# A quantised feed-forward block: layer norm in token layout by one product per tile, and the bias as a product of one row

### What is the reference?

```python
x = x + jnp.tanh(g_ffn[1]) * _L1_ffn_ref(_layernorm(x, axis=-1), w1, b1, w2, b2)

def rmsnorm(x):
    return x * jax.lax.rsqrt(jnp.mean(x * x, axis=-1, keepdims=True) + EPS)

def act_quant(x):
    scale = 127.0 / jnp.clip(jnp.max(jnp.abs(x), axis=-1, keepdims=True), 1e-05)
    q = jnp.clip(jnp.round(x * scale), -128.0, 127.0) / scale
    return x + jax.lax.stop_gradient(q - x)
...
def bitlinear(x, w, b):
    xq = act_quant(rmsnorm(x))
    wq = weight_quant(w)
    return jnp.einsum('bsd,fd->bsf', xq, wq) + b
h = bitlinear(x, w1, b1)
h = jax.nn.gelu(h, approximate=False)
return bitlinear(h, w2, b2)
```

### Which lines change?

The layer norm in front of the block goes. `f1_pe` multiplies each tile of `x` with the centring matrix, the tile being the stationary operand, so that the product is centred and has tokens on the partitions. ScalarE squares from PSUM (two chunks tile by tile with the sum, two whole), VectorE takes the maxima from PSUM. The layer norm's factor of each token is then computed in the small 128x16 arrays, by a logarithm and two exponentials, ahead of a second logarithm and exponential for the block's own norm. VectorE quantises from PSUM. The scales that multiply the bias are turned into rows by 16 products of 32 columns, four partition groups apart, and copied by ScalarE; the bias is then a product of one row of scales with one row of the bias, issued two tiles at a time in two row groups. GpSimd no longer spreads these scales, and adds the output bias to `x` behind the last quantisation. Later layer norms have their counts lowered by one block.

```diff
-        UP_BANKS = 2, 3, 6, 7
+        UP_BANKS = 4, 5, 6, 7
+        ROWS_BANK = 7
+        F1_BACK = 880
+        back_rows = sc1[:, 0:CH]
...
         def f1_pe(pe):
 
             for c in range(NC):
-                pe.wait_ge(sem("ln_done"), 5 * NC + c + 1)
+                pe.wait_ge(sem("x_dt"), c + 1)
                 for t in range(NT):
-                    ins = nc.tensor.transpose(bank(c)[:, t * P:(t + 1) * P], part(xn, NT * c + t, P), ident)
+                    ins = nc.tensor.matmul(bank(c)[:, t * P:(t + 1) * P], part(x, NT * c + t, P), C("centre"), start=True, stop=True)
                 ins.then_inc(sem("f1_xT"), 1)
             pe.wait_ge(sem("f1_weights"), 2)
-            pe.wait_ge(sem("f1_copied"), NC)
+            pe.wait_ge(*need("f1_back", 1))
+            for c in range(NC):
+                for t in range(NT):
+                    at = F1_BACK + NT * c + t
+                    ins = nc.tensor.matmul(bank(ROWS_BANK)[32 * t:32 * t + 32, c * P:(c + 1) * P], small[:, at:at + 32], ident,
+                                           start=True, stop=True)
+            ins.then_inc(sem("f1_diag"), 1)
...
             def up(c):
                 pe.wait_ge(sem("f1_qT_saved"), c + 1)
-                for t in range(NT):
-                    k = NT * c + t
-                    if t == 0:
-                        pe.wait_ge(*need("f1_diag", c + 1))
+                for two in range(0, NT, 2):
                     if c > 0:
-                        pe.wait_ge(sem("f1_g"), k - NT + 1)
-                    nc.tensor.matmul(bank(UP_BANKS[t]), spread_out[:, k, :], W("f1_b1"), start=True, stop=False)
-                    nc.tensor.matmul(bank(UP_BANKS[t]), part(q1t, k, P), w1q, start=False, stop=True).then_inc(sem("f1_up"), 1)
+                        pe.wait_ge(sem("f1_g"), NT * (c - 1) + two + 2)
+                    for t in (two, two + 1):
+                        nc.tensor.matmul(bank(UP_BANKS[t]), back_rows[32 * t:32 * t + 1, c * P:(c + 1) * P], W("f1_b1")[32 * t:32 * t + 1, :],
+                                         start=True, stop=False)
+                    for t in (two, two + 1):
+                        nc.tensor.matmul(bank(UP_BANKS[t]), part(q1t, NT * c + t, P), w1q, start=False, stop=True).then_inc(sem("f1_up"), 1)
+                    if two == 0 and c + 1 < NC:
+                        tokens_back(c + 1)
 
             tokens_back(0)
+            pe.wait_ge(sem("f1_copied"), 1)
             for c in range(NC):
-                if c + 1 < NC:
-                    tokens_back(c + 1)
                 up(c)
...
-            pool.wait_ge(*need("f1_back", 1))
+            pool.wait_ge(sem("f1_xT"), NC)
+            pool.wait_ge(sem("f1_q"), NC)
             for c in range(NC):
-                spread(c, f1s["back"]).then_inc(sem("f1_diag"), 1)
-            for c in range(NC):
-                pool.wait_ge(sem("ln_centred"), 5 * NC + c + 1)
                 nc.gpsimd.tensor_scalar(part(x, c), part(x, c), gated_b2, None, ALU.add).then_inc(sem("f1_x"), 1)
...
         def f1_act(act):
             for c in range(NC):
                 act.wait_ge(sem("f1_xT"), c + 1)
-                nc.scalar.activation(part(xt, c), bank(c), ACT.Copy).then_inc(sem("f1_copied"), 1)
-                act.wait_ge(sem("f1_copied"), c + 1)
-                nc.scalar.activation(part(sc2, c), part(xt, c), ACT.Square).then_inc(sem("f1_square"), 1)
-            act.wait_ge(sem("f1_ms"), NC)
+                if c < 2:
+                    for t in range(NT):
+                        nc.scalar.activation(part(sc2, NT * c + t, P), bank(c)[:, t * P:(t + 1) * P], ACT.Square,
+                                             accum_out=f1s["ms"][:, NT * c + t:NT * c + t + 1]).then_inc(sem("f1_square"), 1)
+                else:
+                    nc.scalar.activation(part(sc2, c), bank(c), ACT.Square).then_inc(sem("f1_square"), 1)
+            act.wait_ge(sem("f1_ms"), 2)
+            act.wait_ge(sem("f1_square"), 2 * NT)
+            nc.scalar.activation(f1s["log1"], f1s["ms"], ACT.Ln, bias=C("eps"), scale=1.0 / P).then_inc(sem("f1_ln"), 1)
+            act.wait_ge(sem("f1_ln"), 1)
+            nc.scalar.activation(f1s["power"], f1s["log1"], ACT.Exp, scale=-1.0).then_inc(sem("f1_r"), 1)
+            nc.scalar.activation(f1s["r1"], f1s["log1"], ACT.Exp, scale=-0.5).then_inc(sem("f1_r"), 1)
+            act.wait_ge(*need("f1_normed", 1))
             nc.scalar.activation(f1s["ln"], f1s["ms"], ACT.Ln, bias=C("eps"), scale=1.0 / P).then_inc(sem("f1_ln"), 1)
...
             act.preload_act_table(ACT.Gelu)
+            act.wait_ge(*need("f1_diag", 1))
+            nc.scalar.activation(back_rows, bank(ROWS_BANK), ACT.Copy).then_inc(sem("f1_copied"), 1)
             save_tokens(0)
-            save_tokens(1)
+            act.wait_ge(*need("f1_deq1", 1))
             for k in range(TILES):
...
-                if k in (3, 7):
-                    save_tokens(k // NT + 2)
+                if k in (1, 5, 9):
+                    save_tokens(k // NT + 1)
...
-                dve.wait_ge(sem("f1_copied"), c + 1)
-                nc.vector.tensor_reduce(f1s["mx"][:, at], by_tile(part(xt, c)), AX.X, ALU.max, apply_absolute_value=True)\
+                dve.wait_ge(sem("f1_square"), (NT, 2 * NT, 2 * NT + 1, 2 * NT + 2)[c])
+                nc.vector.tensor_reduce(f1s["mx"][:, at], by_tile(bank(c)), AX.X, ALU.max, apply_absolute_value=True)\
                     .then_inc(sem("f1_max"), 1)
-                dve.wait_ge(sem("f1_square"), c + 1)
+            for c in range(2, NC):
+                at = slice(NT * c, NT * c + NT)
+                dve.wait_ge(sem("f1_square"), 2 * NT + c - 1)
                 nc.vector.tensor_reduce(f1s["ms"][:, at], by_tile(part(sc2, c)), AX.X, ALU.add).then_inc(sem("f1_ms"), 1)
...
+            dve.wait_ge(sem("f1_r"), 1)
+            nc.vector.tensor_tensor(f1s["ms"], f1s["ms"], f1s["power"], ALU.mult).then_inc(sem("f1_normed"), 1)
+            dve.wait_ge(sem("f1_r"), 2)
+            step(nc.vector.tensor_tensor(f1s["mx"], f1s["mx"], f1s["r1"], ALU.mult))
...
-            step(nc.vector.reciprocal(f1s["deq"], f1s["scale"]))
-            step(nc.vector.tensor_scalar(f1s["deq"], f1s["deq"], f1w["mean1"], None, ALU.mult))
+            step(nc.vector.tensor_tensor(f1s["rs"], f1s["rs"], f1s["r1"], ALU.mult))
 
             def quantise_tokens(c):
                 for k in range(NT * c, NT * c + NT):
-                    ins = nc.vector.tensor_scalar(part(xt, k, P), part(xt, k, P), f1s["rs"][:, k:k + 1], ROUND, ALU.mult, ALU.add)
+                    ins = nc.vector.tensor_scalar(part(xt, k, P), bank(c)[:, k % NT * P:(k % NT + 1) * P], f1s["rs"][:, k:k + 1], ROUND,
+                                                  ALU.mult, ALU.add)
...
-                if k in (0, 2):
-                    quantise_tokens(2 + k // 2)
+                if k in (1, 4):
+                    quantise_tokens(2 + k // 4)
...
-            ln_pe(pe, x, 5 * NC, ready="x_dt")
             f1_pe(pe)
...
-            ln_act(act, 5 * NC)
             f1_act(act)
...
-            ln_dve(dve, xn, 5 * NC)
             f1_dve(dve)
```

More of the change, by code:

```diff
@@ L34 @@
 LSTEPS = HP // PH * (S // BT)
-LN_A3 = 8 * NC
+LN_A3 = 7 * NC
 LN_LOCAL = LN_A3 + 1
@@ L164, in build @@
         reused = {
-            "lo_k": ("f1_copied", NC), "lo_kr": ("f1_xT", NC), "lo_lnq": ("f1_square", NC), "lo_mx": ("f1_ms", NC),
-            "lo_nk": ("f1_ln", 1), "lo_nq": ("f1_r", 1), "lo_o1": ("f1_q", NC), "lo_o2": ("f1_qT", NC),
+            "lo_k": ("f1_copied", 1), "lo_kr": ("f1_xT", NC), "lo_lnq": ("f1_square", 2 * NT + 2), "lo_mx": ("f1_ms", 4),
+            "lo_nk": ("f1_ln", 2), "lo_nq": ("f1_r", 3), "f1_normed": ("f1_ms", 2), "f1_deq1": ("f1_ms", 3), "lo_o1": ("f1_q", NC), "lo_o2": ("f1_qT", NC),
             "lo_p": ("f1_qT_saved", NC), "lo_pn": ("f1_ln2", 1), "lo_pt": ("f1_r2", 1), "lo_q": ("f1_q2T", NC),
@@ L1188, in build @@
             ("ms", "mx", "r", "ln", "mr", "rec", "scale", "deq", "ms2", "mx2", "r2", "ln2", "mr2", "rec2", "scale2", "deq2"))}
-        f1s["rs"], f1s["rs2"], f1s["back"] = (small[:, 768 + 16 * i:768 + 16 * i + TILES] for i in range(3))
+        f1s["rs"], f1s["rs2"], f1s["r1"], f1s["power"], f1s["log1"] = (small[:, at:at + TILES] for at in (768, 784, 928, 944, 960))
+        f1s["back"] = small[:, F1_BACK:F1_BACK + TILES]
         gated_b2, round_col = small[:, 820:821], small[:, 821:822]
@@ L1293, in f1_act @@
                 act.wait_ge(sem("f1_xT"), c + 1)
-                nc.scalar.activation(part(xt, c), bank(c), ACT.Copy).then_inc(sem("f1_copied"), 1)
-                act.wait_ge(sem("f1_copied"), c + 1)
-                nc.scalar.activation(part(sc2, c), part(xt, c), ACT.Square).then_inc(sem("f1_square"), 1)
-            act.wait_ge(sem("f1_ms"), NC)
+                if c < 2:
[11 more added lines that the diff above has]
+            act.wait_ge(*need("f1_normed", 1))
```

(48 more changed lines are left out.)

### What does the profiler show before the change?

One profiled execution on the slowest core, in us unless ns is written; L12 is line 12 of the kernel. 1 busy time (PEld: TensorE's weight loads), 2 busy tenths in 40 slices (PEclk: granted clock), 3 DMA queues, 4 the chain that ended last, 5 costly groups with the idle time before them and its releaser, 6 DMA issues.

```text
span 850.1 us, 13375 instructions; the slowest of 8 cores (847.5 to 850.1 us)
## 1 busy us (share of the span) xinstructions
PE 645.2 (76%) x4843; PEld 399.1 (47%) x4846; DVE 588.2 (69%) x1247; ACT 482.1 (57%) x827; POOL 297.3 (35%) x255
## 2 busy tenths in 40 slices
PE   5698898969950017557798744689999999999995
PEld 2455343534320014225455311357777777767774
DVE  2677364864258885786467277378888888888883
ACT  3367637601360015466689264157777778777774
POOL 0456000481220000420556022155665554444550
PEclk9689999989985559688889876599999999999997
DMA  7286000000101000000000110220321414141010
GB/s 199 69 277 217 1 0 0 1 0 1 50 13 29 16 3 1 0 1 0 1 1 2 64 61 0 85 79 17 128 67 59 136 30 152 32 164 32 24 31 22
DMA packets 13280, 43.93 MB, mean 52 GB/s; under 512 B 3888, under 2 KB 5280, under 8 KB 10912
## 3 DMA queue, kind: packets, MB, share of 16 engines
q1 hardware_dynamic: 11088, 31.56, 11.9%
q10 hardware_dynamic: 2128, 11.52, 4.0%
HBM read 33.06 MB, written 0.13 MB: 39 GB/s over the span
## 4 chain that ended last, share of the span: by engine, by line
PE 57%; DVE 23%; ACT 12%; issue 5%; POOL 1%; DMA 1%; ACTq 0%; DVEq 0%; SPq 0%
PE ps L1756 5%; PE ps L357 4%; PE ps L1820 3%; PE ps L1855 3%; PE ps L364 3%; PE ps L1792 2%; PE ps L1880 2%; PE ps L1903 2%; PE ps L1848 2%; PE ps L1800 2%; PE ps L1860 2%; PE ps L249 2%; DVE big L1043 2%; PE ps L252 2%; PE ps L1228 2%
## 5 line engine op out<-in xcount | busy, mean ns | idle before, releaser
L469 POOL TENSOR_TENSOR scratch<-scratch,small 128x1024 f32<-128x1024 f32 x32 | 60.9, 1904 | 47.3 <-DVE small L524 47.3
L2182 POOL TENSOR_TENSOR scratch<-big 128x512 f32<-128x512 f32 x24 | 35.9, 1496 | 102.2 <-issue 92.9
L269 DVE TENSOR_TENSOR xn<-ps,scratch 128x512 f32<-128x512 f32 (+1 forms) x33 | 22.5, 683 | 47.0 <-ACT scratch L264 46.9
L1277 POOL TENSOR_TENSOR scratch<-constants,small 128x512 f32<-128x512 f32 x8 | 9.6, 1227 | 126.3 <-DVE small L1395 104.4
L1756 PE MATMUL ps<-big 128*128 128x128 f32 x384 | 51.5, 284 | 2.2 <-ACT big L1998 2.2
L1756 PEld LDWEIGHTS ps<-big 128*128 128x128 f32 x384 | 48.2, 197 | 9.9 <-issue 8.6
L259 ACT ACTIVATE scratch<-ps 128x512 f32<-128x512 f32 (+1 forms) x34 | 19.6, 577 | 58.4 <-PE ps L249 58.3
L524 DVE TENSOR_REDUCE small<-scratch 128x16 f32<-128x1024 f32 x32 | 39.0, 1218 | 16.3 <-ACT scratch L447 13.9
L357 PE MATMUL ps<-constants,scratch 128*128 128x128 f32 x256 | 40.1, 307 | 11.1 <-ACT scratch L418 9.2
L413 ACT ACTIVATE big<-ps 128x1024 f32<-128x1024 f32 x32 | 32.8, 1024 | 23.3 <-PE ps L357 23.2
L2202 POOL TENSOR_TENSOR big<-scratch 128x512 f32<-128x512 f32 x24 | 37.0, 1542 | 24.7 <-DVE scratch L2286 24.7
(11 more groups left out here) (394 smaller groups left out, 1930.4 us busy)
## 6 DMA issues: line engine op xcount, KB each, us to landing
big<-local_attn ACTq DMA_DIRECT2D x4, 2050.0 KB, 10.5
big<-fside SPq DMA_DIRECT2D x8, 1024.0 KB, 6.6
xn<-y SPq DMA_DIRECT2D x24, 192.0 KB, 2.6
big<-local_attn SPq DMA_DIRECT2D x2, 2050.0 KB, 10.8
big<-y SPq DMA_DIRECT2D x24, 128.0 KB, 2.3
big<-local_ffn ACTq DMA_DIRECT2D x4, 537.5 KB, 4.4
weights<-weights_d SPq DMA_DIRECT2D x1, 2100.5 KB, 13.1
constants<-constants_d SPq DMA_DIRECT2D x1, 1356.5 KB, 11.2
```

The costliest lines, as they stand in the source:

```text
L469: nc.gpsimd.tensor_tensor(by_head(prob[j % 3]), by_head(prob[j % 3]), per_head(mx[j % 2]), ALU.subtract)\
L2182: nc.gpsimd.tensor_tensor(by_pair(uq), by_pair(q_sw), shared_table(1, blk), ALU.mult).then_inc(sem("lo_uq"), 1)
```

### How fast was the old version?

| what | value |
|---|---|
| time, median of 3 runs | 851.59 us |
| the profiled execution's time, and span of its slowest core | 851.93 us, 850.1 us |
| busy in the span: PE, DVE, ACT, POOL | 76%, 69%, 57%, 35% |
| first centring product of the block | 326.03 us |
| last L269 (layer norm's scaling) ends | 336.34 us |
| last sum of squares (L1380) ends | 341.09 us |
| L1298 and L1300 (logarithm, exponential) | 0.32 and 0.23 us |
| small steps of the scales, L1385 to L1389 | 0.17 to 0.25 us each |
| L1401 x4, at 344.25 and at 354.97 us | 3.67 and 0.86 us |
| granted clock of TensorE, 337.0 to 348.5, 348.5 to 353.0, 353.0 to 362.0, 362.0 to 372.0 us | 0.64, 0.50, 0.95, 1.00 |

### What happened to the run time?

The edit saved 0.51% of the run time.

| | before | after |
|---|---|---|
| time, median | 851.56 us | 847.43 us (846.79 to 847.71) |
| ratio, 95% interval | | 0.9949 (0.9932 to 0.9966) |
| span of the slowest core | 850.1 us | 845.2 us (core 7) |
| first product of the block to first Gelu | 27.61 us | 16.28 us |
| first Gelu to the logarithm behind the loop | 19.53 us | 25.22 us |

The change is faster by 4.1 us where 13.2 us were forecast. In some executions of the experiments one die ran visibly slower than the other; those are left out of every time given here.

The account below looks back on a forecast made before the run. It took a serial stretch to bound the time up to the first Gelu, then the scalar and, even more, the vector engine to bound the loop: 851.6 - 12.4 - 0.8 = 838.4 us, range 836.0 to 841.2.

Parts of the forecast that it names:

- Normalising in the small arrays and turning by the centring product brings the first Gelu 12.4 us earlier: Ahead of the up-projection loop: statistics end near 333.0 us, first quantisation near 337.4, first Gelu near 341.2, 12.4 us earlier.
- Two one-row products overlap: In the up-projection loop: one-row bias products in two row groups should overlap, 1.3 us for two tiles.
- A pair and its main products take 1.3 us, and then VectorE bounds the loop: In the up-projection loop: two tiles take 1.3 us on the matrix engine; then scalar and, even more, vector engine bound it.
- The forecast gain of 0.8 us: In the up-projection loop: 0.8 us gained, as the start runs at the half clock.
- VectorE needs 17 us for the loop: In the up-projection loop: sixteen maxima, seven squares and two late quantisations come to 17 us on the vector engine.
- The clock is low only at the start, after the wait: The waiting matrix engine has the half clock for the first bias pair and the loop's start.
- Slower, by 18 us or more and with a chance of 0.02, only if a less busy TensorE stays at the half clock through the loop and the stages after it: Loop and later stages: a less busy matrix engine staying at half clock costs 18 us or more, about 855 us; slower 0.02.
- Behind the loop nothing changes: Behind the up-projection loop: nothing changes, and the next stages start as much earlier.

### Why was the prediction wrong?

**The main cause.** The loop over the 16 tiles ran with TensorE at 1.2 GHz, and with its bias products one row high, two at a time, the clock did not rise. It took 25.22 us from the first Gelu to the logarithm behind it, against 19.53 before, and so gave back 5.7 of the 11.3 us that the new layer norm had won. TensorE was busy in all of the 22 us from 341.5 to 363.5 at a granted clock of 0.50. With the bias products in pairs that cover all 128 rows of the array, and nothing changed in banks, order or waits, the clock rose to 1.00 a few microseconds into the loop, the same stretch took 18.3 us, and the kernel 840.16 us instead of 847.43. (In that run most rows of the bias table held zeros, and each tile's bias was multiplied by a sum of two tiles' scales. The zeros made no difference: with the same table and products of 32 rows the kernel took 847.52 us.) With both such products in the same 64 rows, the clock stayed at 0.50 and the kernel took 861.78 us.

Point by point:

- *Normalising in the small arrays and turning by the centring product brings the first Gelu 12.4 us earlier.* The mechanism was right: 16.28 us from the first product instead of 27.61, 11.3 us earlier. About half of the missing 1.1 us lay ahead of the end of the first quantisation, half between it and the first Gelu, where the sixteen products that turn the scales into rows took 1.97 us, and ScalarE copied the rows (0.60 us) before it saved the tokens.
- *Two one-row products overlap.* They do: 2.01 us a pair, where two of 64 rows in the same half of the array took 3.71 us at the same clock of 0.50. The Trainium skill, in TensorEngine Tiling (Array Packing), under Key Properties, says that different tiles can load weights and multiply in parallel; these two times agree.
- *A pair and its main products take 1.3 us, and then VectorE bounds the loop.* This step failed. It took 0.86 and 0.22 us from 128-row products at a granted clock of 1.00 and applied them to one-row products. A pair of these and its two main products take 2.01 and 0.96 us at 0.50, together 2.97 us, so TensorE went on bounding the loop, more than before. The forecast gain of 0.8 us became a loss of 5.7.
- *VectorE needs 17 us for the loop.* Nearly: without the bias products the stretch from first Gelu to logarithm took 18.0 us and ended on VectorE's maxima and squares. That kernel took 837.49 us, partly because no pair stood ahead of the first Gelu, and the one with pairs over all rows 840.16, so the predicted 838.4 us lay near what the kernel takes when TensorE does not bound the loop.
- *The clock is low only at the start, after the wait.* The start was indeed cold, but that was not what kept it so. With six extra 128-row products in the wait, the loop started at full clock (1.13 us for the first pair), was at 0.50 from the second pair on with TensorE never idle, and took 25.2 us as in the changed kernel. This run was 3 to 4 us faster than the change all the same, 1.4 us of it from an earlier first Gelu.
- *Slower, by 18 us or more and with a chance of 0.02, only if a less busy TensorE stays at the half clock through the loop and the stages after it.* The half clock in the loop came, with a TensorE that was busy without a gap there, so the condition was the wrong one and the chance too small. The price was overstated: the loop lost 5.7 us, as an overlapped pair at the half clock takes 2.01 us, against 1.72 for two wide products one after the other at the full clock, and the 11.3 us won ahead of the loop kept the kernel faster. (18 us on top of 838.4 would also be 856 and not the 855 that it named.)
- *Behind the loop nothing changes.* The rest of the span was 1.5 us longer. In all the runs it lay between 475.8 and 478.9 us, 478.6 with the loop at full clock and 476.6 with the six extra products, so it does not follow the loop's clock. The traces show where it arose: from the logarithm to the block's last addition to `x` the kernel before took 28.6 us and the changed one 30.2. (The block before ran from 326.0 to 401.7 us, under a tenth of the span, so over nine tenths lie outside it and not two thirds.) In the same 3 us, 24.2 us behind the logarithm, TensorE was busy throughout in both, at 1.00 before (first line) and at 0.50 after:

```profile
397.40:400.40 3.00, 3.00 (x21) 1.98 (x19) 1.58 (x3) 2.76 (x4) 0.00 (x0) 1.00 0.00 0
391.00:394.00 3.00, 3.00 (x15) 2.09 (x13) 0.69 (x1) 1.94 (x2) 0.00 (x0) 0.50 0.02 5
```

  One core of the kernel before (core 1) had 0.60 there, and 478.4 us behind the logarithm, so this is not the change's alone. What set the clock there stays open.

In numbers, for the slowest cores: 11.33 us won ahead of the first Gelu, 5.69 lost in the loop, 1.5 lost behind it, and 0.77 won because this core began the block sooner, which is chance: 4.9 us of span. The time, a median of four runs, fell by 4.1 us.

### What carries over to other kernels?

A product of one row was no shorter here than a wide one: a pair of them, overlapping, took 1.13 us at the full clock, and one product of 128 rows 0.86. What it can win is overlap with a product in another row group, and that is to be priced at the clock it will run at, not the clock of the wide products it replaces. Read the granted clock of the stretch after such a change: a busy TensorE at 0.50 is the sign. In this kernel spreading the pair over all rows cut the loop from 25.2 to 18.3 us. The version that was run mixes the scales of two tiles; one that keeps this time and adds the reference's bias was not run. When an engine is freed in one part of a loop, look for the next floor by a run that leaves the suspected work out; here it was VectorE at 18.0 us.

### What was not expected of the hardware?

A TensorE that is busy without a gap can stay at the half clock: 22 us at 0.50 with one-row pairs, each pair followed by two main products of 128 rows. Two 32-row products at once left it there as well, and so did 64-row products one at a time; two 64-row products at once, or one of 128, let it rise to 1.00. Zeros in the bias table made no difference between these: all but the one-row pairs had the same table. Whether it is the rows at work in one moment or their average over a stretch that counts, these runs do not tell apart. The Trainium skill, in TensorE: Matmul & The Clock Gate, under What's actually happening, says that a monitor sets the clock by how busy the engine has recently been, half when idle and full when busy. Here the measured clock was half in a loop with no idle time, and by that measurement busy time as the profile counts it does not by itself tell the clock.

The trace of the kernel before had a hint of it, in the stretch ahead of the block, where the products of the alignment path (32 rows each, in all four row groups in turn) follow a long wait. The windows of core 0:

```profile
316.00:318.00 2.00, 2.00 (x24) 1.77 (x24) 1.60 (x6) 1.17 (x3) 0.00 (x0) 0.50 0.00 0
318.00:320.00 2.00, 2.00 (x28) 1.81 (x24) 0.00 (x0) 1.33 (x2) 0.00 (x0) 0.54 0.00 0
320.00:322.00 2.00, 2.00 (x44) 1.96 (x40) 0.00 (x0) 0.00 (x0) 0.00 (x0) 1.00 0.00 0
```

There the clock did rise from 0.50 to 1.00 under narrow products, with all four row groups at work. Four one-row products at once were not tried in this loop.
